# First tokens ahead of the second-layer weights, later token count, bursts every 12 tiles, last rows added in unit 15

## What was changed

The order of the quarters (`ORDER`) stays 0, 1, 2, 3, so the edits that go through `quarter` (and their like in NS, E, T and PV, left out below) change no tile. `FFN_STEP` goes from 11 to 12 and puts the 18 bursts at tiles 8 and 20 of a unit; `FFN_AT` stays. Three score tiles instead of two go ahead of a burst's body, and two steps of side work instead of one are left out. The routing steps 3 to 5, with the count of tokens (`tot0`), go from tiles 3 to 5 to tiles 6 to 8, the scatters start at tile 10 instead of 8. The load of the first tokens is issued at tile 74 ahead of that of the second-layer weights, before at tile 77 behind them (76), and their transposes (`fT0`) go from tile 77 to 79. The gathers start at tile 298 with a step of 10, before at 292 with 12; the additions of the last batch go from the end to tile 377 of 384, and the row sums of the last unit ahead of the last band.

```diff
@@ -32,18 +32,25 @@
 JP = JG + 1
 NW = 4
 LV = 3
-FFN_AT, FFN_STEP = 3 * NK + 8, 11
-XC_AT, XC_STEP = 12 * NK + 4, 12
+ORDER = [0, 1, 2, 3]
+ENDS = [4, 8, 16, 24]
+FFN_AT, FFN_STEP = 3 * NK + 8, 12
+XC_AT, XC_STEP = 12 * NK + 10, 10
 BS = 4
 POOL_SET = 1
 WQ = [384, 512]
 
 
+def quarter(k):
+
+    i = [k < e for e in ENDS].index(True)
+    return i, ORDER[i]
+
+
 def tile(k):
-    return (k, [0, 1]) if k < 8 else (8 + (k - 8) // 2, [(k - 8) % 2])
-
-
-ENDS = [4, 8, 16, 24]
+    i, Q = quarter(k)
+    n = k - (ENDS[i - 1] if i else 0)
+    return (4 * Q + n, [0, 1]) if Q < 2 else (4 * Q + n // 2, [n % 2])
 
 
 def split(name):
@@ -110,11 +117,11 @@
         its.extend([("LB", c), ("M", f"xT{c}"), ("D", f"xT{c}"), ("GT", c)] + zeros[c - 1:c])
         if c == 3:
             its.extend([("LX", 1), ("LS", 3), ("LS", 4), ("LS", 5)])
-    route = {i: i for i in range(6)}
+    route = {0: 0, 1: 1, 2: 2, 6: 3, 7: 4, 8: 5}
     bursts = {}
     for q in range((NBLK + BS - 1) // BS):
         p = FFN_AT + FFN_STEP * q
-        bursts[p + (p % NK == 14)] = q
+        bursts[p + (2 if p % NK == 13 else 1 if p % NK == 14 else 0)] = q
     last = NK * U
     late = []
     for p in range(last + LT + LV + 1):
@@ -124,9 +131,9 @@
         if p < last:
             its.append(("S", u, k))
             late.append(("E", u, k))
-        if p - 1 in bursts:
-            burst(bursts[p - 1])
-        if p not in bursts:
+        if p - 2 in bursts:
+            burst(bursts[p - 2])
+        if p not in bursts and p - 1 not in bursts:
             its.extend(late)
             for x, u_, k_ in late:
                 for Q in range(4):
@@ -135,6 +142,8 @@
             late = []
         if LT <= p < last + LT:
             its.append(("T", *divmod(p - LT, NK)))
+        if p == last + LT:
+            its.append(("RS", U - 1))
         if p >= LT + LV:
             u_, k_ = divmod(p - LT - LV, NK)
             if k_ + 1 in ENDS:
@@ -167,23 +176,23 @@
             if route[p] == 3:
                 both("tot0")
             its.append(("RT", route[p]))
-        if 8 <= p < 8 + 2 * NT:
-            its.append(("SC", p - 8))
-        if p == FFN_AT - 4:
-            its.append(("W2",))
-        if p == FFN_AT - 3:
-            its.extend([("FX", 0)] + [("FL", i) for i in range(NW)])
+        if 10 <= p < 10 + 2 * NT:
+            its.append(("SC", p - 10))
+        if p == FFN_AT - 6:
+            its.extend([("FX", 0), ("W2",)] + [("FL", i) for i in range(NW)])
+        if p == FFN_AT - 1:
             both("fT0")
             its.append(("FX", 1))
         if p - 4 in bursts and BS * bursts[p - 4] % 4 == 4 - BS and (BS * bursts[p - 4]) // 4 + 2 < NQ:
             its.append(("FX", (BS * bursts[p - 4]) // 4 + 2))
         if p >= XC_AT and (p - XC_AT) % XC_STEP == 0 and (p - XC_AT) // XC_STEP < B:
-            its.append(("XG", (p - XC_AT) // XC_STEP))
-        if p - 9 >= XC_AT and (p - 9 - XC_AT) % XC_STEP == 0 and (p - 9 - XC_AT) // XC_STEP < B - 1:
+            b = (p - XC_AT) // XC_STEP
+            its.extend(([("XB", b)] if b == B - 1 else []) + [("XG", b)])
+        if p - 9 >= XC_AT and (p - 9 - XC_AT) % XC_STEP == 0 and (p - 9 - XC_AT) // XC_STEP < B:
             its.append(("XC", (p - 9 - XC_AT) // XC_STEP))
-        if p not in bursts:
+        if p not in bursts and p - 1 not in bursts:
             step()
-    its.extend([("XB", B - 1), ("XC", B - 1), ("RS", U - 1), ("BD", U - 1), ("RV", U - 1)])
+    its.extend([("BD", U - 1), ("RV", U - 1)])
     both(f"rs{U - 1}", f"o{B - 1}")
     return its
 
...
```

More of the change, by code:

```diff
@@ L459, in _ @@
                 elif x_[0] == "NS":
-                    u, Q = x_[1:]
+                    u, at = x_[1:]
+                    Q = ORDER[at]
                     w, pitch = WQ[Q % 2], JG * WIN + R
-                    sp.wait_ge(s_exped, NK * u + ENDS[Q])
-                    if Q == 0:
+                    sp.wait_ge(s_exped, NK * u + ENDS[at])
+                    if at == 0:
                         after(sp, band_in, 64 * (u - 1))
@@ L471, in _ @@
                         sp.dma_start(dst, src).then_inc(near_out[Q % 2], 16)
-                    if Q == 3:
+                    if at == 3:
                         for i in range(2):
@@ L630, in _ @@
                     j, gs = tile(k)
-                    s, n, Q = NK * u + k, C * (j + 1), j // 4
-                    w = 4 * u + Q
+                    s, n, (at, Q) = NK * u + k, C * (j + 1), quarter(k)
+                    w = 4 * u + at
                     if k == 0:
@@ L779, in transpose_probs @@
                 j, gs_ = tile(k)
-                s, Q = NK * u + k, j // 4
-                w, kbs = 4 * u + Q, 2 * WQ[Q % 2] // 64
+                s, (at, Q) = NK * u + k, quarter(k)
+                w, kbs = 4 * u + at, 2 * WQ[Q % 2] // 64
                 dve.wait_ge(s_exped, s + 1)
@@ L784, in transpose_probs @@
                     after(dve, pv_done, w - 1)
-                    if w == 1:
+                    if u == 0 and Q == (1 if ORDER[0] == 0 else 3):
                         dve.wait_ge(gate_filled, B)
@@ L977, in scores, with values @@
                 last.then_inc(s_filled, 1)
-            def values(u, Q):
+            def values(u, at):
                 b, hb = divmod(u, 2)
-                pe.wait_ge(t_done, NK * u + ENDS[Q])
-                if Q == 0:
+                Q = ORDER[at]
+                pe.wait_ge(t_done, NK * u + ENDS[at])
+                if at == 0:
                     pe.wait_ge(v_ready, u + 1)
@@ L991, in values @@
                         last = mm(CX[hb][r0:r0 + C, 128 * Q + lo:128 * Q + 128], vz[u % 2][:, kb, g, :], PT[Q % 2][:, g, kb, lo:128],
-                                  start=(Q == 0 and kb < 2), stop=False, skip_group_check=True)
+                                  start=(at == 0 and kb < 2), stop=False, skip_group_check=True)
                 last.then_inc(pv_done, 1)
```

## What the kernel has to compute

```
x:  8 batches x 512 tokens x 128        xn = layernorm(x)
out = x + attention(xn) + ffn(xn)

attention: 16 heads of 8, rotary, causal, positions clipped to -32..32
    scores = q.k + q.rel[clip(pos_k - pos_q)]
    p      = softmax(where(causal, scores, -1e18))
    ctx    = p.v + p.rel[...]           -> ctx @ w_o.T
ffn: 8 experts, 128 -> 512 -> 128, the 2 most likely experts of each token
    h = gelu(xn @ W1[e] + b1[e]);  y_e = h @ W2[e] + b2[e]
    y = sum over e of y_e * P_norm[e]
```

## Where the time went without the edit

| | before |
|---|---|
| time, median of 3 runs | 850.83 us |
| profiled execution: time, span | 849.17 us, 847.4 us |
| TensorE busy | 617.2 us (73%) |
| VectorE busy | 522.2 us (62%) |
| ScalarE busy | 444.2 us (52%) |
| GpSimd busy | 325.8 us (38%) |
| granted TensorE clock, mean | 0.877 |
| TensorE idle for ScalarE's exponential (L968) | 84.8 us, 88 times |
| load of a group of tokens (256 KB), issue to landing, median of 18 | 5.3 us |

### Profiler output for the unedited kernel

The page is one execution under the profiler, slowest core; times in us unless marked ns, Lnnn a source line. Parts: engine busy times, 40 slices in busy tenths (PEclk is TensorE's granted clock), DMA queues, the critical chain, the costliest instruction groups (busy, mean ns, idle before and its releaser), DMA issues. The chain is left out here.

```text
span 847.4 us, 25575 instructions
## 1 busy us (share of the span) xinstructions
PE 617.2 (73%) x10380; PEld 449.6 (53%) x10380; DVE 522.2 (62%) x1199; ACT 444.2 (52%) x1410; POOL 325.8 (38%) x311
## 2 busy tenths in 40 slices
PE   3485576763578877888778988887888697686663
PEld 2372353452456565665656656666667455354442
DVE  2738687653266755656555555655555877787982
ACT  0212365443366566676476666667667545463640
POOL 1810777885011622126021243211440336555330
PEclk9857697877799999999999999999999889776876
DMA  7693248748585847964677468588775766879622
GB/s 226 245 347 108 73 130 219 172 124 230 168 180 136 220 115 214 206 156 128 148 222 190 119 145 170 139 226 179 175 186 147 159 135 176 218 160 225 152 64 50
DMA packets 206533, 143.62 MB, mean 169 GB/s; under 512 B 142992, under 2 KB 181008, under 8 KB 204112
## 3 DMA queue, kind: packets, MB, share of 16 engines
q1 hardware_dynamic: 194336, 103.62, 50.3%
q0 software_dynamic: 9776, 31.81, 13.6%
q10 hardware_dynamic: 2304, 6.55, 2.1%
HBM read 90.82 MB, written 53.28 MB: 170 GB/s over the span
## 5 line engine op out<-in xcount | busy, mean ns | idle before, releaser
L642 ACT ACTIVATE P<-S,nmax 128x160 f32<-128x160 f32 (+15 forms) x512 | 246.5, 486 | 282.3 <-DVE nmax L773 161.6
L794 DVE STREAM_TRANSPOSE PT<-P 128x320 f32<-128x320 f32 (+11 forms) x384 | 207.6, 541 | 13.5 <-ACT P L642 10.8
L968 PE MATMUL S<-kst,qst 72*32 72x32 bf16 (+15 forms) x2048 | 149.2, 311 | 90.0 <-ACT P L642 84.8
L976 PE MATMUL S<-bias_s,id_s 128*32 128x64 f32 (+1 forms) x3072 | 193.4, 328 | 4.7 <-issue 4.7
L773 DVE TENSOR_REDUCE nmax<-S 128x1 f32<-128x288 f32 (+7 forms) x256 | 140.3, 548 | 69.2 <-PE S L976 67.0
L559 POOL DMA_INDIRECT ffn<-in_w1x,widx x71 | 67.7, 954 | 261.3 <-DVE ffn L853 252.0
L968 PEld LDWEIGHTS S<-kst,qst 72*32 72x32 bf16 x2048 | 57.1, 102 | 185.3 <-ACT P L642 148.2
L976 PEld LDWEIGHTS S<-bias_s,id_s 128*32 128x32 f32 x3072 | 107.6, 122 | 15.9 <-issue 6.9
L621 ACT ACTIVATE ffn<-M,ffn 128x128 f32<-128x128 f32 x284 | 81.2, 369 | 41.4 <-PE M L949 37.6
L642 ACT ACTIVATION_READ_ACCUMULATOR P<-S,nmax 128x1 f32 x512 | 100.7, 197 | 0.0
L949 PE MATMUL M<-w_s,ffn 128*128 x568 | 76.9, 284 | 21.8 <-ACTq L624 21.8
(11 more groups left out here) (122 smaller groups left out, 624.4 us busy)
## 6 DMA issues: line engine op xcount, KB each, us to landing
bias_s<-bias_d SPq DMA_DIRECT2D x64, 264.0 KB
near_d<-P SPq DMA_DIRECT2D x128, 128.0 KB
qst<-part_q SPq DMA_DIRECT2D x48, 192.0 KB
kst<-part_k SPq DMA_DIRECT2D x48, 192.0 KB
bias_d<-qr_s SPq DMA_DIRECT2D x16, 528.0 KB, 4.6
band<-near_d SPq DMA_DIRECT2D x64, 128.0 KB
xg_d<-band ACTq DMA_DIRECT2D x9, 512.0 KB, 8.3
ffn<-xg_d SPq DMA_DIRECT2D x18, 256.0 KB, 5.3
```

The source lines that it names most:

```text
L642: ins = nc.scalar.activation(P[Q % 2][:, base:base + n], S[s % NS][:, 256 * o:256 * o + n], ACT.Exp, bias=nmax[:, s % NS, g:g + 1], accum_ ...
L794: nc.vector.transpose(dst, src).then_inc(t_done, 1)
L968: mm(m[C * a:C * a + C, 256 * o:256 * o + n], qst[i][0:KS, 2 * a + g, C * j:C * j + C], kst[i][0:KS, 2 * a + g, 0:n], start=(o == 0), stop ...
L976: last = mm(dst, id_s[:, C * a:C * a + C], near, start=False, stop=True, skip_group_check=True)
```

## On the chip

Run time went down by 1.5%.

The changed kernel took 836.34 us (median of 4 runs, 833.04 to 838.71), the kernel before 849.43 us in the same comparison: ratio 0.9845, 95% interval 0.9813 to 0.9877, or 13.1 us less. The profiled execution took 838.71 us with a span of 836.9 us, against 847.4 us, so the two traces explain 10.5 us of the 13.1.

The account below looks back on a forecast made before the run. The prediction took a transfer, not an engine, as the limit around the first feed-forward burst. From 850.8 it subtracted 8 (first loads), 2.5 (end, net) and 2 (bursts), predicting 838 us, range 829 to 847.

Parts of the forecast that it names:

- First loads: Around the first feed-forward burst: token load ahead of weights cuts 6 us of wait, two score tiles fill 2 us; 8 us.
- the two tiles: Around the first feed-forward burst: two more score tiles go first and fill the end of the wait; 2 us.
- The end: Behind the last tile: with additions and row sums ahead, the band's transpose can start at about 830.7, 4 us earlier.
- What the moved additions and gathers give back: Unit 15: 2.2 us of additions move in where VectorE is mostly busy, giving back about 1.5 us; net 2.5 us.
- The bursts: Third score tile covers part of the 21.8 us second matmuls wait for ScalarE, partly given back through exponentials; 2 us.
- Counting and scattering later: Early routing: later token count and scatters leave the sum as it is.
- The strongest way to the other side: Bursts every 12 tiles: late near stores hold exponentials, weights hold TensorE; then 855 us; slower given 0.06.
- first step: Of the slower case: output projection slips a unit, SyncE waits, near stores delay exponentials 2 us in each of 8 batches.
- second step: Of the slower case, at the first burst: weights instead of tokens hold TensorE for the same 17 us.

## Afterwards

### Why the prediction was right in its sum and wrong in four of its terms

The time, 836.3 us against 838 forecast, was met by luck in part: the terms have errors that cancel. The gain of 13.1 us has no single cause. By the two traces it is a sum of gains at the first loads (5.3 us), in the bursts (4.3 us), in the early tiles by the later scatters and count (3.8 us by tile 76) and behind the last tile (4.3 us), less 6.8 us lost among the gathers and 0.5 us before the first tile: 10.5 us, the difference of the profiled spans.

**First loads: forecast 8 us, measured 5.3 us.** The mechanism, tokens ahead of weights and in place earlier, was right. With the loads and the token transposes put back as before, the wait was 17.2 us again instead of 11.4, tiles 76 to 84 took 37.4 us against a mean of 31.6 us in four kernels with the changed loads, and the kernel lost about 4.5 us. Two parts of the term were off. The forecast took 5.3 us for the token load, the median over the whole kernel; here it took 9.9 us, in a stretch where the DMA engines were busy throughout (share 1.02 from 200.71 to 210.60). And it took the issue time from the kernel before, 206.9 us, where it came at 200.7, as 3.3 us had been gained by then and the stores ahead were issued faster. From tile 76 to the token transposes the time fell from 19.5 to 14.9 us, 4.6 and not 6, and the rest of the stretch gave 0.7 of the 2 us that were forecast for the two tiles. That the weights would have landed by the second matmul was right: it starts at 219.65 without a wait for them. With only the order of the two loads swapped back the stretch took 34.9 us: the order is worth about 3.3 us and the earlier place the rest. The Trainium skill, page "DMA: Bandwidth & Descriptors", section "Issuing engines are not separate DMA queues", says that transfers started by different engines share the same 16 DMA engines and interleave; the trace agrees, as the last of GpSimd's first-layer weights, issued at 202.3, landed 11.7 us later, behind the tokens.

**The end: forecast 4 us, measured 4.3 us.** With the last additions and row sums ahead of it, the band's transpose waits only for the band. The forecast read this from where the band's load was issued, and that is the part of it that was right in size. One reading under it was not: it took 2.9 us or less for a load of x, which is the shortest of those whose landing the trace has (2.9 to 6.0 us). The band itself was there 2.2 us after its last issue (821.95 to 824.16).

**What the moved additions and gathers give back: forecast 1.5 us, measured about 9 us.** This is the step that failed worst. The forecast priced only VectorE's 2.2 us of additions and passed over the gathers, whose first place went from tile 292 to 298 and whose step from 12 to 10. With gathers, additions and end put back the kernel took 828.64 us, ratio 0.9797 to the kernel before, against 0.9845: tiles 288 to 383 took 140.4 us instead of 149.7, and the end 25.9 instead of 21.7. Against the mean of six kernels with the changed late stage, 148.9 us, the loss is 8.5. So where +2.5 us was forecast for this part of the change, it cost 5.1 us by the traces and 4.1 by the ratios.

The largest piece with a cause that shows is 4.7 us in tiles 296 to 304. There the last rotation of q stands behind eight gathers in GpSimd's program: its terms are there at 685.75, it starts at 692.90, and TensorE waits 8.3 us for it, 3.5 us with the gathers put back. From tile 288 on there are only two rotations, for k and q of the last batch. From tile 292 the first gathers stand ahead of both and run in time in which GpSimd is idle; from tile 298 they stand between the two. With all gathers four tiles later still, behind both rotations, that stall was gone (tiles 300 to 306 in 9.7 us instead of 19.2), but tiles 306 to 383 took 11.7 us more: in the late stage VectorE waited 7.0 us instead of 1.4 for gathers, and stood once for 6.0 us behind a stop of TensorE that nothing in the trace explains. The other 4.6 us, from tile 304 on, are in part the last batch's additions; whether the step of 10 costs the rest was not shown, as a step of 12 with the additions of the last batch inside the loop was not tried.

**The bursts: forecast 2 us, measured 4 to 6.5 us, and not for the reason given.** With two tiles ahead of a burst the kernel took 841.96 us at a step of 12 and 840.01 us at a step of 11 (ratios 0.9922 and 0.9924 against 0.9845), and 439.1 and 439.6 us from tile 84 to 288, against 429.8 to 439.2, mean 435.4, in six kernels with three. So the times put the gain down to the third tile and nothing to the step; they compare different sessions, and the traces alone would not carry it. The forecast expected it from the second matmuls' waits for ScalarE. Those fell from 19.6 to 12.1 us through the step, without any gain, and only to 10.0 us through the third tile, while waits for exponentials rose from 28.8 to 37.4 us. By which path the third tile saves its time stays open.

**Counting and scattering later: forecast nothing, measured 3.8 us by tile 76.** The forecast gave no reason for leaving this out of the sum. For the count it was near the truth: its wait of 7.7 us went, and waits for exponentials grew by 7.0. What it missed was GpSimd. Before, five scatters of 1.27 us each stood ahead of the rotation of q, which started 3.3 us after its terms were there, and TensorE waited 4.2 us for it; with scatters from tile 10 there are three, the rotation starts 0.1 us after its terms, and the wait is 1.0 us. With the count alone put back, tiles 0 to 24 took 48.3 us, against 47.7 changed and 52.4 before, in one execution; by tile 76 half of the gain was left. It is the same mechanism that costs 4.7 us at the first gathers, and reading it here would have shown it there.

**The strongest way to the other side**, that with a burst every 12 tiles near stores hold up exponentials and the weights hold TensorE, had a true first step. In the burst stage ScalarE's wait for near stores rose from 10.9 us to 25.2 us; with two tiles at a step of 12 it was 13.9 us. So the longer wait came mostly with the third tile and not with the step. Yet the stage was 4 us shorter and not longer, so most of that wait was off the path. Its second step, the weights holding TensorE instead of the tokens, did not come, as the second matmuls show.

### What to carry to other kernels

An indirect transfer occupies GpSimd while it is issued, so the group of eight here is 10 us in which nothing behind it in that engine's program starts. When its place moves, first ask which arithmetic of GpSimd comes next and who needs it, and where GpSimd was idle before. A change of several parts is best priced by one stretch of time between two landmarks for each part, since the sum can be right with terms that are off by 3 to 8 us. And a landing time is taken from the stretch in question, not from the median over the kernel.

### What the runs showed of the hardware

Two things were not expected. A scatter or gather of 128 rows holds GpSimd for 0.95 us and 0.30 us of issue each in the median (no gather or scatter of the kernel before took over 1.38 us), and the next one follows at once. The Trainium skill, page "Perfetto Trace Analysis", section "DMA Instruction — SWDGE (GPSIMD)", puts the end of such a row at the moment when the engine's last core has finished writing descriptors and not when the data has moved; the trace agrees, as the rows of the first-layer weights last 0.95 us and their data landed 3.4 to 11.7 us after the start. And the same work does not repeat its length: between tiles 84 and 288 the changed kernel and the five others whose bursts are the same took 429.8 to 439.2 us, at granted clocks of 0.96 to 0.97, while tiles 0 to 24 took 47.7 or 47.8 us in five of them, at granted clocks of 0.73 to 0.77. A gain of 4 us in a stage of 440 us needs several traces; in the early stage of 48 us a difference of 0.6 us stands out from five that agree within 0.1.
